# A mixture-of-experts block behind cross-attention: k_stack loads issued earlier, and expert weights loaded in pieces of 128 numbers

## The chip, the core and the metric

The kernel runs on one core of a Trainium2 chip. The metric is the device time of one execution in microseconds (us), the median of several runs. The core has a matrix engine (TensorE, in the profile PE, with its weight loads as PEld), VectorE (DVE), ScalarE (ACT), GpSimd (POOL) and SyncE (SP), which here does nothing but issue DMAs. Each engine runs its own instruction stream in order and waits on semaphores; 16 DMA engines carry all transfers.

## The reference

The input x has 32 batches of 256 rows of 256 numbers, the context 32 batches of 256 rows of 192. Two layers are added to x in turn:

```python
q = (layernorm(x) @ q_w + q_b); k, v = split(ctx @ kv_w + kv_b)      # 16 heads of 16
x = x + softmax(q k^T / 4) v @ proj_w + proj_b
logits = layernorm(x) @ gate_w + gate_b                              # 64 experts, top 3, softmax of the three
pos = running count of each expert's tokens; valid = pos < 128       # per expert at most 128 tokens
h = gelu(rows of the expert @ w1[e] + b1[e])                         # 256 -> 1024
y = h @ w2[e] + b2[e]                                                # 1024 -> 256
x = x + sum over a token's experts of gate * y
```

All is float32. The expert weights are w1 (64, 256, 1024) and w2 (64, 1024, 256), 1 MB each per expert.

## The kernel before, in words

**Attention stage.** The 32 batches go through a pipeline written by hand. One round of it (`iteration`) handles batch b0 (projections), b1_ (row maxima of the scores), b2_ (exponentials and values), b3 (output projection, second layernorm) and b4 (routing). Each round has 16 steps, one for each head. Rounds 6 to 29 run in a hardware loop, the ones before and after it are written out. q and k are split into three bfloat16 parts each; the parts are stored to DRAM (`store_parts`, L360, DMA at L368) and loaded back so that six pairs of parts lie one below the other in `q_stack` and `k_stack` (`load_stack`, L330, three DMAs at L341 for each half of the heads). Each load waits until the old stack has been used (L336) and until the store has landed (L338). Two rows of `q_stack` take the negated row maxima (`load_neg`, L350, two DMAs of 4 KB at L357).

On TensorE, step s of a round has `scores_max` for b1_ (L460: q_stack and k_stack, two matmuls at L466) and then `scores_exp` for b2_ (L470, two matmuls at L476). At s = 0 and s = 8 the first waits for the six stack DMAs of its half (L463) and the second for the two DMAs of the maxima (L473). The last part of a round on SyncE, in the order of issue, is: the store of k_parts and `load_q(b0, 0)` (L403 to L405), `load_neg(b1_, 0)` (L407), `load_k(b0, 0)` (L409), the store of x1 (L413). The next round begins with `load_q(b1_, 1)`, which waits for the last `scores_exp` of the round.

**Expert stage.** After the last round the 64 experts follow one another. For each, GpSimd gathers the 128 rows of its tokens (`gather`, L1238, up to seven ahead) and at the end adds the scaled result to the output rows (`scatter`, L1247; each waits for the one before to land). SyncE loads w1 and w2 into two rings of four buffers, `w1r` and `w2r` (`load_in` L416, DMA L421; `load_out` L423, DMA L428), 1 MB each; `load_in` waits until the expert four before has used its w1, `load_out` until its w2 is used. `load_group` (L430) issues w1 of expert e + 1 and then w2 of expert e. Experts 0 to 3 are loaded during the last rounds of the attention stage. TensorE's order is `expert_in(e)` (L671, 16 matmuls of 128 columns at L679), `expert_turn(e + 1)` (L668, two transposes) and `expert_out(e - 1)` (L684: one matmul for the bias at L689, eight of 256 columns at L693). ScalarE applies the gelu (L834), VectorE turns and scales (L1065, L1083).

Of the kernel before, what the change touches and what calls it, by code (L numbers as in the profile page):

```python
# [40 lines left out]
P = 128  # L41
NB, S, D = 32, 256, 256
M, DC = 256, 192
NH, HD = 16, 16
E, CAP, HID, TOPK = 64, 128, 1024, 3
# [3 lines left out]
NK = D // P  # L49
# [12 lines left out]
RING = 4  # L62
GX = 8
YS = 4
NJ = HID // P
DMA = 16
# [17 lines left out]
def batch(pair, odd, lag):  # L84

    return Batch(pair + (odd - lag) // 2, (odd - lag) % 2)


def wait(engine, semaphore, value):

    if not isinstance(value, int) or value > 0:
        engine.wait_ge(semaphore, value)
# [21 lines left out]
def build(nc, x, ctx, q_w, q_b, kv_w, kv_b, proj_w, proj_b, gate_w, gate_b, w1, b1, w2, b2, out):  # L114
# [3 lines left out]
    with ExitStack() as stack:  # L118
        def sb(name, shape, dtype=F32):
            return stack.enter_context(nc.sbuf_tensor(name, shape, dtype))  # L120
# [7 lines left out]
        def sems(name, n=2):  # L128
            return [sem(f"{name}{i}") for i in range(n)]
# [80 lines left out]
        borrowed = sb("borrowed", [E, P])  # L210
        slot_tok = sb("slot_tok", [P, E], U32)
        b1T = sb("b1T", [P, NJ, E])
        w1r = [sb(f"w1r{r}", [P, HID // D, NK, D]) for r in range(RING)]
        w2r = [sb(f"w2r{r}", [P, NJ, D]) for r in range(RING)]
        b2_raw = sb("b2_raw", [P, D])
        b2_parts = sb("b2_parts", [P, D], F32R)
        picks = sb("picks", [P, E], F32R)
# [16 lines left out]
        hT, gxT = [], []  # L234
# [14 lines left out]
        y_all = [bank[:].rearrange("p a t -> p (a t)")[:, 0:D] for bank in (wd_ps, av_ps)]  # L249
# [34 lines left out]
        w1_in, w2_in = sems("w1_in", RING), sems("w2_in", RING)  # L284
# [7 lines left out]
        def settle(engine):  # L292

            engine.sem_inc(pace, 1)
# [10 lines left out]
        def _(sp):  # L305
# [24 lines left out]
            def load_stack(b, hf, stack, dram, runs, stored):  # L330

                p = b.parity
                cols = slice(hf * HALF * S, (hf + 1) * HALF * S)
                heads = slice(hf * HALF, (hf + 1) * HALF)

                wait(sp, st_p, b.n * NH - 2 * NH + (hf + 1) * HALF)  # L336
                settle(sp)
                wait(sp, stored[p], (b.half + 1) * DMA)  # L338
                settle(sp)
                for blk, part, parts in runs:  # L340
                    sp.dma_start(stack[p][blk * HD:(blk + parts) * HD, heads, :].rearrange("r h t -> r (h t)"),  # L341
                                 dram[p][part * HD:(part + parts) * HD, cols]).then_inc(stack_in[p][hf], DMA)

            def load_q(b, hf):
                load_stack(b, hf, q_stack, q_dram, Q_RUNS, q_out)

            def load_k(b, hf):
                load_stack(b, hf, k_stack, k_dram, K_RUNS, k_out)

            def load_neg(b, hf):  # L350

                p = b.parity
                heads = slice(hf * HALF, (hf + 1) * HALF)
                for i, (part, done) in enumerate(((neg1, neg1_s), (neg2, neg2_s))):
                    wait(sp, done, b.n * 2 + hf + 1)
                    settle(sp)
                    sp.dma_start(q_stack[p][ROWS + i:ROWS + i + 1, heads, :].rearrange("r h t -> r (h t)"),  # L357
                                 part[:]).then_inc(neg_in[p][hf], DMA)
# [13 lines left out]
            def iteration(pair, odd):  # L372
                b0, b1_, b2_, b3, b4 = (batch(pair, odd, lag) for lag in range(5))
                nxt = batch(pair, odd, -2)
                p = b0.parity
                if b1_.valid:
                    load_q(b1_, 1)
                    load_k(b1_, 1)
                if isinstance(b1_.n, int) and b1_.n >= NB:
                    for e in preload[b1_.n - NB]:  # L380
                        load_in(e, e)
                        load_out(e, e)
                if nxt.valid and (not isinstance(nxt.n, int) or nxt.n >= 2):
                    wait(sp, xn_s, b0.n * NT + NT)
                    settle(sp)
                    sp.dma_start(xb[p][:], x_t[nxt.n]).then_inc(x_in[p], DMA)
                    wait(sp, cT_p, b0.n + 1)
                    settle(sp)
                    sp.dma_start(cb[p][:], ctx_t[nxt.n]).then_inc(c_in[p], DMA)
                if b2_.valid:  # L390
                    wait(sp, x1_s, b2_.n - 1)
                    settle(sp)
                    sp.dma_start(xr[p][:], x_t[b2_.n]).then_inc(xr_in[p], DMA)
                    load_neg(b2_, 1)
                if b0.valid:
                    store_parts(b0, q_dram, q_parts, q1_s, qp_s, q_out)
                if b4.valid:
                    wait(sp, rg_s, b4.n + 1)
                    wait(sp, rx_s, b4.n * NT + NT)
                    settle(sp)  # L400
                    sp.dma_start(rows_dram[bass.ts(b4.n, S), :].rearrange("(t p) n -> p t n", p=P),
                                 rows[p][:]).then_inc(rows_out[p], DMA)
                if b0.valid:  # L403
                    store_parts(b0, k_dram, k_parts, k1_s, kp_s, k_out)
                    load_q(b0, 0)  # L405
                if b1_.valid:
                    load_neg(b1_, 0)  # L407
                if b0.valid:
                    load_k(b0, 0)  # L409
                if b3.valid:  # L410
                    wait(sp, x1_s, b3.n + 1)
                    settle(sp)
                    sp.dma_start(out_rows[bass.ts(b3.n, S), :].rearrange("(t p) n -> p t n", p=P),  # L413
                                 x1[:]).then_inc(x1_out[b3.parity], DMA)

            def load_in(e, r):  # L416

                if not isinstance(e, int) or e >= RING:
                    wait(sp, h_p, (e - RING) * 2 + 2)
                    settle(sp)  # L420
                sp.dma_start(w1r[r][:], w1[e].rearrange("(c p) (s n) -> p s c n", p=P, n=D)).then_inc(w1_in[r], DMA)  # L421

            def load_out(e, r):  # L423

                if not isinstance(e, int) or e >= RING:
                    wait(sp, y_p, e - RING + 1)
                    settle(sp)
                sp.dma_start(w2r[r][:], w2[e].rearrange("(j p) n -> p j n", p=P)).then_inc(w2_in[r], DMA)  # L428

            def load_group(use, final=False):  # L430

# [6 lines left out]

            preload = ((0,), (1, 2), (3,), ())
            ramp_up(iteration, FIRST, 1)  # L440
            ramp_up(iteration, 1, 2 * LOOP_FROM)
            steady(sp, iteration)
            ramp_down(iteration)

# [8 lines left out]
        def _(pe):  # L453
            mm, tr = nc.tensor.matmul, nc.tensor.transpose
# [188 lines left out]
            for j in range(NJ):  # L643
                last = tr(st_ps[0][:].rearrange("p a t -> p (a t)")[:, j * E:(j + 1) * E],
                          b1n[:, j * P:(j + 1) * P], ident[0:E, 0:E])
            last.then_inc(b1_p, 1)

            for c in range(NK):
                last = mm(st_ps[1][:, 0], vb_cols[:, c, :], wp[:, c, :], start=(c == 0), stop=(c == NK - 1))
# [21 lines left out]
            def expert_in(use, r):  # L671

                e, p, w = use * GX + r, r % 2, r % RING
                wait(pe, gxT_s, e + 1)
                wait(pe, w1_in[w], use * (2 * DMA) + (1 + r // RING) * DMA)
                wait(pe, h_s, (e - 1) * NJ)
                for j in range(NJ):
                    for c in range(NK):
                        last = mm(h_ps[p][j // 4][:].rearrange("p a t -> p (a t)")[:, (j % 4) * CAP:(j % 4 + 1) * CAP],  # L679
                                  w1r[w][:, j // 2, c, (j % 2) * P:(j % 2 + 1) * P], gxT[p][:, c, :], start=(c == 0), stop=(c == NK - 1))  # L680
                    if j % 4 == 3:
                        last.then_inc(h_p, 1)

            def expert_out(use, r):  # L684

                e, p, w = use * GX + r, r % 2, r % RING
                wait(pe, pick_s, e + 1)
                wait(pe, y_s, e - 1)
                mm(y_all[p], pick[p][:], b2_parts[:], start=True, stop=False)  # L689
                wait(pe, h_s, e * NJ + NJ)  # L690
                wait(pe, w2_in[w], use * (2 * DMA) + (1 + r // RING) * DMA)
                for j in range(NJ):
                    last = mm(y_all[p], hT[p][:, j, :], w2r[w][:, j, :], start=False, stop=(j == NJ - 1))  # L693
                last.then_inc(y_p, 1)

            def group(use, first=False, final=False):
# [26 lines left out]
            with pe.Fori(1, E // GX - 1) as use:  # L723
                group(use)
            group(E // GX - 1, final=True)
            expert_out(E // GX - 1, GX - 1)


# [564 lines left out]
```

## Time and profile before

| | before |
|---|---|
| median of 3 runs | 1313.07 us (1312.51 to 1313.9) |
| time of the profiled execution | 1320.82 us |
| its span | 1319.1 us |
| TensorE matmuls busy | 1228.0 us, 93% |
| VectorE, ScalarE, GpSimd busy | 58%, 51%, 52% |
| mean granted clock of TensorE | 0.974 |
| DMA queue of SyncE | 249,680 packets, 253.78 MB, 64.3% of 16 engines |
| DMA queue of GpSimd | 12,288 packets, 18.88 MB, 6.4% |

The page cuts the span into 40 slices:

```profile
PE   3689999999999999999999995699999999999997
PEclk9889999999999999999999986799999999999999
DMA  4636556465655646566564536499999999999992
GB/s 120 148 99 166 160 159 176 136 175 141 170 163 156 174 138 172 143 169 165 157 173 127 148 119 228 146 320 329 326 326 322 328 316 329 323 332 320 329 305 52
```

A digit is a tenth of the slice (9 is 90% or more), a slice is 33 us. The first 24 slices are the attention stage, the last 15 the expert stage, with a change-over in between. PEclk is the clock granted to TensorE in tenths of 2.4 GHz, DMA the mean busy share of the 16 DMA engines, GB/s what they moved.

### The profile page before, as it was taken

The page shows a single profiled execution, that of the slowest core. Times are in us where ns is not written, and L with a number is a line of the kernel's source. Part 1 is how long each engine was busy: PE and PEld are TensorE (multiplying, and loading weights), DVE is VectorE, ACT ScalarE, POOL GpSimd, SP SyncE. Part 2 cuts the span into 40 slices and gives each one's busy share as a digit, 9 for nine tenths or more (in the row PEclk, how much of TensorE's full clock was granted, in tenths as well). Part 3 has the DMA queues.
Part 4 walks back from the last instruction along what each step waited for, and adds up shares of the span by engine and source line. Part 5 has one row for each costly group of instructions (what it writes and reads, how often), then busy time and mean ns, then how long its engine had stood idle before and what let it go on. Part 6 is the DMA issues. An engine that isn't in the chain of part 4 may idle for free. (4 is left out here: it accounts for less than half of the span.)

```text
span 1319.1 us, 34391 instructions
## 1 busy us (share of the span) xinstructions
PE 1228.0 (93%) x10259; PEld 1025.7 (78%) x10259; DVE 767.0 (58%) x2422; ACT 667.9 (51%) x1636; POOL 679.5 (52%) x1073
## 2 busy tenths in 40 slices
PE   3689999999999999999999995699999999999997
PEld 2467777777777777777777763699999999999997
DVE  3458988988989898898989786211212121111111
ACT  4266767666666766767666652223232323232322
POOL 4335667676666766666676623434343433333322
PEclk9889999999999999999999986799999999999999
DMA  4636556465655646566564536499999999999992
GB/s 120 148 99 166 160 159 176 136 175 141 170 163 156 174 138 172 143 169 165 157 173 127 148 119 228 146 320 329 326 326 322 328 316 329 323 332 320 329 305 52
DMA packets 262020, 273.32 MB, mean 207 GB/s; under 512 B 16208, under 2 KB 247376, under 8 KB 261968
## 3 DMA queue, kind: packets, MB, share of 16 engines
q1 hardware_dynamic: 249680, 253.78, 64.3%
q0 software_dynamic: 12288, 18.88, 6.4%
q8 instruction: 28, 0.46, 0.1%
q14 instruction: 24, 0.20, 0.0%
HBM read 219.65 MB, written 52.43 MB: 206 GB/s over the span
## 5 line engine op out<-in xcount | busy, mean ns | idle before, releaser
L887 DVE TENSOR_REDUCE mx<-sm_ps 128x2 f32<-128x512 f32 x512 | 340.6, 682 | 63.8 <-PE sm_ps L466 61.2
L762 ACT ACTIVATE prob<-st_ps 128x512 f32<-128x512 f32 x512 | 293.2, 594 | 56.9 <-PE st_ps L476 54.6
L1247 POOL DMA_INDIRECT out<-prob,idx x64 | 101.9, 1592 | 254.1 <-DVE prob L1083 130.1
L466 PE MATMUL sm_ps<-k_stack,q_stack 96*128 96x256 bf16 x1024 | 201.8, 280 | 28.0 <-DMA k_stack<-k_dram 26.1
L476 PE MATMUL st_ps<-q_stack,k_stack 98*128 98x256 bf16 x1024 | 197.6, 275 | 1.2 <-DMA q_stack<-neg 0.7
L834 ACT ACTIVATE prob<-st_ps,b1c 128x128 f32<-128x128 f32 x256 | 73.1, 368 | 159.1 <-PE st_ps L679 159.1
L834 ACT ACTIVATE prob<-sm_ps,b1c 128x128 f32<-128x128 f32 x256 | 73.0, 369 | 157.4 <-PE sm_ps L679 157.4
L466 PEld LDWEIGHTS sm_ps<-k_stack,q_stack 96*128 96x128 bf16 x1024 | 81.7, 99 | 80.4 <-issue 44.1
L489 PE MATMUL av_ps<-prob,v_ones 128*32 128x256 f32 x2048 | 140.5, 393 | 0.0
L1067 DVE TENSOR_SCALAR pick<-picks 128x128 fp32r (+1 forms) x64 | 14.5, 227 | 195.4 <-PE wd_ps L693 97.7
L679 PEld LDWEIGHTS sm_ps<-prob,w1r 128*128 128x128 f32 x1024 | 121.1, 194 | 2.5 <-DVE prob L1065 0.9
L679 PE MATMUL sm_ps<-prob,w1r 128*128 128x128 f32 x1024 | 121.4, 277 | 0.5 <-DVE prob L1065 0.5
L679 PEld LDWEIGHTS st_ps<-prob,w1r 128*128 128x128 f32 x1024 | 119.3, 192 | 2.4 <-DVE prob L1065 0.8
L679 PE MATMUL st_ps<-prob,w1r 128*128 128x128 f32 x1024 | 119.6, 275 | 0.5 <-DVE prob L1065 0.5
L693 PE MATMUL wd_ps<-w2r,prob 128*128 128x256 f32 x512 | 115.7, 379 | 0.0
L693 PE MATMUL av_ps<-w2r,prob 128*128 128x256 f32 x512 | 115.7, 379 | 0.0
L476 PEld LDWEIGHTS st_ps<-q_stack,k_stack 98*128 98x128 bf16 x1024 | 99.3, 98 | 17.6 <-ACT prob L762 1.9
L693 PEld LDWEIGHTS wd_ps<-w2r,prob 128*128 128x128 f32 x512 | 95.1, 190 | 11.6
L693 PEld LDWEIGHTS av_ps<-w2r,prob 128*128 128x128 f32 x512 | 95.0, 190 | 11.6
L489 PEld LDWEIGHTS av_ps<-prob,v_ones 128*32 128x32 f32 x2048 | 54.1, 110 | 50.4 <-issue 22.3
L1120 POOL TENSOR_SCALAR q_parts<-left 128x512 bf16<-128x512 f32 x32 | 19.9, 620 | 110.0 <-DVE left L868 110.0
L732 ACT ACTIVATE turned<-wd_ps 128x512 f32<-128x512 f32 x64 | 38.1, 595 | 52.4 <-PE wd_ps L625 48.1
(179 smaller groups left out, 2229.8 us busy)
## 6 DMA issues: line engine op xcount, KB each, us to landing
w1r<-in_L_ffn_w SPq DMA_DIRECT2D x64, 1024.0 KB, 7.7
w2r<-in_L_ffn_w SPq DMA_DIRECT2D x64, 1024.0 KB, 7.3
q_dram<-q_parts SPq DMA_DIRECT2D x32, 384.0 KB, 2.8
k_dram<-k_parts SPq DMA_DIRECT2D x32, 384.0 KB, 3.2
q_stack<-q_dram SPq DMA_DIRECT2D x64, 192.0 KB, 3.5
k_stack<-k_dram SPq DMA_DIRECT2D x64, 192.0 KB, 3.2
rows_dram<-rows SPq DMA_DIRECT2D x32, 320.0 KB, 2.5
xb<-in_x SPq DMA_DIRECT2D x32, 256.0 KB, 3.7
```

The costliest lines, as they stand in the source:

```text
L466: last = mm(sm_ps[h % 2][:, t], q_stack[p][0:ROWS, h, t * P:(t + 1) * P], k_stack[p][0:ROWS, h, :], start=True, stop=True)
L476: last = mm(st_ps[h % 2][:, c], k_stack[p][0:ROWS_M, h, c * P:(c + 1) * P], q_stack[p][0:ROWS_M, h, :], start=True, stop=True)
L489: last = mm(av_ps[32 * j:32 * (j + 1), quad % 2], v_ones[b.parity][:, c, 4 * quad + j, :], prob[quad % 2][:, j, c, :], start=(c == 0), sto ...
L679: last = mm(h_ps[p][j // 4][:].rearrange("p a t -> p (a t)")[:, (j % 4) * CAP:(j % 4 + 1) * CAP], w1r[w][:, j // 2, c, (j % 2) * P:(j % 2 ...
L693: last = mm(y_all[p], hT[p][:, j, :], w2r[w][:, j, :], start=False, stop=(j == NJ - 1))
L732: nc.scalar.activation(o, i, ACT.Copy).then_inc(done, 1)
L762: nc.scalar.activation(prob[quad % 2][:, s % 4], st_ps[s % 2][:], ACT.Exp, scale=float(HD) ** -0.5).then_inc(prob_s, 1)
L834: nc.scalar.activation(hT[p][:, j, :], h_ps[p][j // 4][:].rearrange("p a t -> p (a t)")[:, (j % 4) * CAP:(j % 4 + 1) * CAP], ACT.Gelu, bia ...
L887: v.tensor_reduce(mx[b1_.parity][:, :, s], sm_ps[s % 2][:], AX.X, ALU.max).then_inc(mx_s, 1)
L1067: v.tensor_scalar(pick[p][:], picks[:, bass.ds(e, 1)].to_broadcast([P, P]), 1.0, None, ALU.mult).then_inc(pick_s, 1)
L1120: g.tensor_scalar(parts[:, order[1]], left[:], 0.0, 1.0, ALU.add, ALU.mult).then_inc(done, 1)
L1247: g.indirect_dma_start(out_rows[:, :], bass.IndirectOffsetOnAxis(ap=idx[r][:], axis=0), y[r % YS], None, compute_op=ALU.add).then_inc(y_ou ...
```

## The change

In SyncE's round, `load_k(b0, 0)` stands ahead of `load_neg(b1_, 0)`. The loads of w1 and w2 are cut so that each contiguous run in DRAM is 128 numbers (512 bytes) where it was 256 (1,024 bytes); the buffers are laid out to match, w2 is loaded with two DMAs of 512 KB, one for each half of its columns, and its semaphore counts accordingly. The matmul at L693 reads its moving operand as two runs of 128 numbers.

```diff
-        w1r = [sb(f"w1r{r}", [P, HID // D, NK, D]) for r in range(RING)]
-        w2r = [sb(f"w2r{r}", [P, NJ, D]) for r in range(RING)]
+        w1r = [sb(f"w1r{r}", [P, NJ, NK, P]) for r in range(RING)]
+        w2r = [sb(f"w2r{r}", [P, NK, NJ, P]) for r in range(RING)]
@@ iteration (SyncE)
                     load_q(b0, 0)
+                if b0.valid:
+                    load_k(b0, 0)
                 if b1_.valid:
                     load_neg(b1_, 0)
-                if b0.valid:
-                    load_k(b0, 0)
@@ load_in
-                sp.dma_start(w1r[r][:], w1[e].rearrange("(c p) (s n) -> p s c n", p=P, n=D)).then_inc(w1_in[r], DMA)
+                sp.dma_start(w1r[r][:], w1[e].rearrange("(c p) (s n) -> p s c n", p=P, n=P)).then_inc(w1_in[r], DMA)
@@ load_out
-                sp.dma_start(w2r[r][:], w2[e].rearrange("(j p) n -> p j n", p=P)).then_inc(w2_in[r], DMA)
+                for c in range(NK):
+                    sp.dma_start(w2r[r][:, c], w2[e].rearrange("(j p) n -> p j n", p=P)[:, :, c * P:(c + 1) * P]).then_inc(w2_in[r], DMA)
@@ expert_in
-                                  w1r[w][:, j // 2, c, (j % 2) * P:(j % 2 + 1) * P], gxT[p][:, c, :], start=(c == 0), stop=(c == NK - 1))
+                                  w1r[w][:, j, c, :], gxT[p][:, c, :], start=(c == 0), stop=(c == NK - 1))
@@ expert_out
-                wait(pe, w2_in[w], use * (2 * DMA) + (1 + r // RING) * DMA)
+                wait(pe, w2_in[w], use * (4 * DMA) + (1 + r // RING) * (2 * DMA))
                 for j in range(NJ):
-                    last = mm(y_all[p], hT[p][:, j, :], w2r[w][:, j, :], start=False, stop=(j == NJ - 1))
+                    last = mm(y_all[p], hT[p][:, j, :], w2r[w][:, :, j, :], start=False, stop=(j == NJ - 1))
```

## Rows read from the trace of the kernel before

**Rows 1.** Busy time by stretch: one of the attention, one of the expert stage.

```profile
core 0: us, PE busy (x) PEld busy (x) DVE busy (x) ACT busy (x) POOL busy (x), PEclk, DMA share, GB/s
600.00:700.00 100.00, 97.27 (x939) 76.15 (x939) 88.41 (x272) 68.69 (x151) 65.62 (x114) 1.00 0.56 153
1000.00:1100.00 100.00, 100.00 (x696) 94.39 (x695) 19.15 (x66) 32.00 (x112) 38.57 (x42) 1.00 1.03 323
```

**Rows 2.** Chain of waits, 840 to 960 us: start, us, what. One expert.

```profile
862.24 0.22 PE wa_ps L668 x2
862.46 0.12 PE wd_ps L689
862.58 3.45 PE wd_ps L693 x16
866.03 3.57 PE sm_ps L679 x32
```

**Rows 3.** SyncE's waits, 860 to 1300 us: us in total, times, longest.

```profile
SPq L294 <- PE av_ps L693: 89.7, 29, 6.9
```

**Rows 4.** DMA view, 1000 to 1100 us: packets, MB, share; issues, KB, us to landing.

```profile
q1 hardware_dynamic: 28046, 28.28, 85.7%
q0 software_dynamic: 2549, 3.99, 17.0%
...
w1r<-in_L_ffn_w SPq DMA_DIRECT2D x14, 1024.0 KB, 7.8
```

**Rows 5.** DMA view, 1002 to 1003.5 us: weight packets of 1,024 bytes alone.

```profile
DMA packets 526, 0.54 MB, mean 358 GB/s; under 512 B 1, under 2 KB 526, under 8 KB 526
```

**Rows 6.** DMA view, 445.2 to 446.2 us: the q_parts store, packets of 512 bytes.

```profile
DMA packets 557, 0.29 MB, mean 285 GB/s; under 512 B 0, under 2 KB 557, under 8 KB 557
```

**Rows 7.** DMA view, 460.78 to 461.08 us: mostly the context load, 768 bytes.

```profile
DMA packets 133, 0.10 MB, mean 336 GB/s; under 512 B 3, under 2 KB 133, under 8 KB 133
```

**Rows 8.** DMA view, 1003.5 to 1005 us: a scatter among the weights.

```profile
q0 software_dynamic: 124, 0.11, 54.2%
q1 hardware_dynamic: 229, 0.22, 46.3%
```

**Rows 9.** Timeline: the first loads with a wait, and the last result.

```profile
843.03 5.38 SPq L421 DMA_DIRECT2D w1r<-in_L_ffn_w  x2
...
1311.22 0.48 DVE L1083 TENSOR_SCALAR prob<-av_ps,gcol 128x256 f32<-128x256 f32 x1 [3.09 <-PE av_ps L693]
```

**Rows 10.** Timeline of SyncE in one round, and the page's landing time.

```profile
448.12 0.37 SPq L368 DMA_DIRECT2D k_dram<-k_parts  x1
448.86 1.44 SPq L341 DMA_DIRECT2D q_stack<-q_dram  x3
450.50 1.45 SPq L357 DMA_DIRECT2D q_stack<-neg  x2
452.15 1.25 SPq L341 DMA_DIRECT2D k_stack<-k_dram  x3
...
k_dram<-k_parts SPq DMA_DIRECT2D x32, 384.0 KB, 3.2
```

**Rows 11.** What line 466 waited for, 100 to 750 us: us, times.

```profile
  DMA k_stack<-k_dram: 14.6, 27
```

**Rows 12.** Timeline of TensorE in the same round.

```profile
456.04 0.39 PE L466 MATMUL sm_ps<-k_stack,q_stack 96*128 96x256 bf16 x2 [0.41 <-DMA k_stack<-k_dram]
```

**Rows 13.** Timeline: the one time that line 476 waited for the maxima.

```profile
783.85 2.00 SPq L357 DMA_DIRECT2D q_stack<-neg  x2
...
788.75 0.39 PE L476 MATMUL st_ps<-q_stack,k_stack 98*128 98x256 bf16 x2 [0.69 <-DMA q_stack<-neg]
```

**Rows 14.** Busy time before and after a wait of 2.08 us at 759.

```profile
755.50:759.00 3.50, 1.89 (x17) 1.58 (x15) 1.67 (x3) 1.57 (x3) 1.36 (x3) 1.00 0.83 237
759.00:766.00 7.00, 6.54 (x38) 3.81 (x39) 3.33 (x9) 2.47 (x5) 1.43 (x2) 0.51 0.48 125
```

## The prediction, as it was written before the result was known

> **What bounds the kernel now.** I read the stage windows first. Both stages are TensorE's: in the attention stage (to about 780 us) its matmuls are busy 97% of a stretch, and in the expert stage (from 837 us) 100% [rows 1]. But in the expert stage the DMA column stands at 1.03 with 323 GB/s: two resources are full at once, and the question of this change is how far the second is behind the first. The chain of waits of that stage holds TensorE alone: 0.22 (turn) + 0.12 (bias) + 3.45 (eight 256-column matmuls of line 693) + 3.57 (sixteen 128-column ones of line 679) = 7.36 us an expert, with no gap [rows 2]. SyncE's own waits say the same from the other side: it waits for TensorE to free a weight buffer, four rows like the one shown (82 to 90 us each, 115 waits) [rows 3]. So TensorE is ahead by a hair and the DMA follows it. How small the reserve is shows in the DMA view of 1000 to 1100 us: a 1 MB load lands 7.8 us after its issue while one is issued every 3.7 us, so two are always in flight; the two queues' shares are 85.7% and 17.0% of the 16 engines [rows 4].
>
> **The price of a packet.** In the stretch 1002 to 1003.5 us the engines carry weight packets of 1,024 bytes alone: 526 in 1.5 us on 16 engines is 16 x 1500 / 526 = 45.6 ns each [rows 5]. An expert's two matrices are 2 MB, 2,048 such packets, 128 an engine: 5.84 us. GpSimd's queue (gather and scatter) takes 17.0 us of each engine in 100 us [rows 4], in which 100 / 7.36 = 13.6 experts go by: 1.25 us an expert. They don't run beside the others: where the scatter is in (1003.5 to 1005 us), its share is 54.2% and that of the weights falls to 46.3% [rows 8]. So the DMA needs 5.84 + 1.25 = 7.09 us of TensorE's 7.36. The reserve is 0.27 us an expert.
>
> **Weights in pieces of 512 bytes.** The same 2 MB becomes 4,096 packets, 256 an engine. The kernel before has packets of 512 bytes in one place, the store of q_parts: 557 in 1 us, 28.7 ns each [rows 6]. These go to DRAM; weights come from it. The nearest load has rows of 768 bytes (the context): 133 packets in 0.3 us, 36.1 ns [rows 7]. From there to 45.6 ns at 1,024 bytes is 9.5 ns for 256 bytes, and one step further down gives 26.6 ns at 512. So the bounds are 26.6 and 28.7; I take 28.0, nearer the row that has the size itself. Weights: 256 x 28.0 = 7.17 us; with the gathers and scatters 8.42 us an expert (bounds 8.06 and 8.60). That is over 7.36, so the bound changes hands: TensorE will wait for weights in nearly every expert.
> The added 1.06 us times 64 is not the loss, because four ring buffers let TensorE now trail the loads. I count from the DMA. The first load that must wait for a buffer (expert 4) is issued at 843.0 us [rows 9]. Sixty experts are left. A store of 48 packets an engine (1.4 us) lands 3.2 us after its issue [rows 10], so 1.8 us are fixed. The last w2 lands at 843.0 + 1.8 + 60 x 8.42 = 1350.0. Then eight matmuls (3.45, [rows 2]) and from the last result (1311.2, [rows 9]) to the end of the span 7.9 us: 1361.3, against 1319.1: **+42.2 us**. Set equal, this sum gives the break-even: 7.72 us an expert. Below it the ring hides everything, above it each 0.1 us costs 6 us. Both bounds lie above it (+20.6 and +53.0).
> The Trainium skill speaks against this step. "DMA: Bandwidth & Descriptors", section Specifications, names 512 bytes as the least size for line rate, and its section "Why small descriptors are slow (HBM only)" has about 3 cycles of overhead a packet beside one per 32 bytes: 19 cycles instead of half of 35. By that ratio (an estimate from the page) the weights would need 6.3 us instead of 5.84, 7.6 with the other queue, and nothing would be lost. Rows 5 and 6 don't agree with it: half the bytes take 63% of the time, not 54%.
> Other parts of this edit: w2 takes two DMAs instead of one. SyncE issues them while it otherwise waits (339 us of waits in 440, [rows 3]), and their extra completion packets are 4 bytes. Cost nothing; if the issue were late, the loads already queued cover it. The moving operand of line 693 now comes in two pieces of 128 columns. If TensorE paid as for two matmuls of 128, each would take 2 x 3.57/16 = 0.446 instead of 3.45/8 = 0.431, so 0.12 us an expert [rows 2]; it can't gain, since the columns are the same. I take nothing: TensorE has 1 us to spare. Line 680 reads the same columns from another place: nothing. The preload of experts 0 to 3 grows from about 23 to 29 us of engine time, spread from 775 to 837 us; first needed at 837. Covered.
>
> **k_stack ahead of the negated maxima.** In each round TensorE's first scores wait for k_stack: 14.6 us in 27 rounds, 0.54 each, 0.41 in the one shown [rows 11, 12]. There SyncE issues the two loads of the maxima at 450.5 and the three of k_stack at 452.15 [rows 10]. Moved up, load_k brings its own wait along: the k_dram store, issued at 448.12, lands 3.2 us later, 451.3, and SyncE, free at 450.4, stands still for it, with the maxima, the x1 store and the next load_q queued behind. So k_stack is issued at about 451.4, 0.75 us sooner: its wait (0.41 to 0.54) goes. **What is late next** are the maxima: the second is then issued at about 453.65 and line 476 wants it right after line 466's two matmuls, 455.85. I have no landing row for it. From below, the cheapest it could be is nothing late at all; from above, the one time TensorE waited for it (788.75) it had been issued at the end of a 2.00 us pair begun at 783.85, about 3.5 us before [rows 13], which would make 457.1, 1.3 us late. These are 4 KB transfers, the smallest on the queue, so I take 2.3 us (0.1 to 0.2 late): 0.25 us won a round, 7 us in 27. Bounds: 14.6 won, or 0.8 lost a round, 22 lost; the upper end would need each of them to be as slow as the one at 785. At the end of the rounds a wait of about 2 us for k_stack is followed by the clock falling from 1.00 to 0.51 [rows 14]; the 0.75 us may spare one or two such falls, within the same bounds. I take **-7 us** for the whole edit.
>
> **Sum.** 1319.1 + 42.2 - 7 = 1354.3 us of span. The profiled execution took 1320.8 us against a median of 1313.07 for the runs, so I apply the difference: 1313.1 + 35.2 = 1348 us.
>
> **The rivals.** (A) *The reserve is enough.* If a 512-byte load packet costs 25 ns or less, or the gathers cost less than their records say, an expert needs under 7.72 us, TensorE stays the bound, and only the reorder counts: 1313 - 7 = 1306 (the side other than mine). It decides at 25.3 ns (256 x 25.3 + 1.25 = 7.72). Against it: the line through the two load rows ends at 26.6 and the row with the size itself at 28.7 [rows 5 to 7]; for it: 1.3 ns below the lower bound is not far. The page's rule ends here too. With a reorder worth nothing it is 1313. (B) *The source side is dearer*: every piece now comes from another place in DRAM than the one before, where rows of before read 1,024 together. At 30.3 ns a piece, as far above 28.0 as the store row stands over the load line, 9.0 us an expert: 844.8 + 540 + 11.3 = 1396, +77 - 7, 1383. No row shows it. (C) *The clock.* TensorE will stand idle about 1 us in 8.4. Here it fell after a wait of 2 us in one piece [rows 14]. At 1.2 GHz TensorE needs 14.7 us an expert, so it is the bound again as soon as more than 2 us in each expert are at the low level; ten experts wholly there cost 63 us. Against it: a TensorE that falls behind is busy without a break, and the waits come in two pieces of half a microsecond. (D) *The pieces are merged* to 1,024 bytes again: for w1 and w2 each piece's neighbour in the buffer is from another row, so no. 1306.
>
> **How the numbers follow.** Weights bound by the DMA, 8.0 to 8.9 us an expert: 0.72, 1325 to 1376. B 0.10, C 0.04, A 0.12, D 0.02. Range: from 1320 (the lower bound of the packet with most of the reorder's gain) to 1386. About 0.2% is what can be told from no change: faster 0.11, same 0.03 (A with a reorder worth nothing), slower 0.86.
>
> **What would show it.** The expert stage: period 8.4 instead of 7.36, TensorE busy 86 to 88% with waits for w1r and w2r, SyncE no longer waiting for TensorE, weight packets of 512 bytes at 27 to 29 ns, some 285 GB/s. The attention stage: no waits of line 466 for k_stack, small ones of line 476 for the maxima. I am wrong if the stage keeps 7.36, if line 476 waits over 0.5 us a round, or if the clock leaves 1.00.

## The result and the profile after

| | before | after |
|---|---|---|
| median of the runs | 1313.90 us (7 runs) | 1306.48 us (7 runs) |
| ratio of the runs, 95% interval | | 0.9922 [0.9906, 0.9939] |
| time and span of the profiled execution | 1320.82, 1319.1 | 1300.11, 1298.4 |
| packets on SyncE's queue, MB | 249,680, 253.78 | 381,776, 253.78 |

The kernel is 0.8% faster where the prediction had it 2.7% slower. It came out at the time of rival A, 1306 us. The two profiled executions lie at the opposite edges of their kernels' runs (1320.8 where the runs before took 1312.5 to 1320.3, and 1300.1 where those after took 1300.1 to 1307.7), so their difference of 20.7 us is more than the change.

Busy time by stretch, kernel after (columns as in [rows 1]):

```profile
600.00:700.00 100.00, 99.11 (x971) 76.91 (x972) 90.16 (x282) 71.76 (x158) 69.64 (x126) 1.00 0.62 166
...
1000.00:1100.00 100.00, 100.00 (x702) 94.57 (x701) 20.04 (x70) 31.45 (x111) 38.23 (x41) 1.00 1.13 329
```

Against [rows 1] two things moved. In the attention stage TensorE is busy 99.1% instead of 97.3%. In the expert stage it is at 100% as before, at the same pace, but the DMA column has gone from 1.03 to 1.13, still further over the whole of 16 engines. The chain of waits, kernel after, 840 to 864 us:

```profile
841.58 0.22 PE wa_ps L669 x2
841.80 0.12 PE wd_ps L690
841.92 3.45 PE wd_ps L694 x16
845.38 3.57 PE sm_ps L680 x32
```

It is [rows 2] to the hundredth: 7.36 us an expert, no wait for weights, and the moving operand in two runs costs nothing. SyncE still waits for TensorE (kernel after, 860 to 1280 us):

```profile
SPq L294 <- PE av_ps L694: 78.9, 28, 5.2
SPq L294 <- PE wd_ps L694: 75.3, 28, 3.1
SPq L294 <- PE sm_ps L680: 38.0, 22, 2.3
SPq L294 <- PE st_ps L680: 35.6, 21, 2.3
```

That is 228 us in a stretch of 420, where it was 339 in 440 [rows 3]: the loads are later than before, but still ahead of TensorE. How a share of 113% is possible is the DMA view of a stretch with weight packets alone, 1000 to 1000.9 us, kernel after:

```profile
DMA packets 611, 0.31 MB, mean 348 GB/s; under 512 B 0, under 2 KB 611, under 8 KB 611
...
q1 hardware_dynamic: 611, 0.31, 114.6%
```

611 packets in 0.9 us on 16 engines are one every 23.6 ns on each, while their records last 1.146 x 0.9 x 16 / 611 = 27.0 ns each. The records of one engine overlap by 13%: a record lasts 27.0 ns, and the next packet comes after 23.6. The store of 512-byte pieces, in the same trace (458.1 to 459.1 us), still goes at 16 x 1000 / 558 = 28.7 ns:

```profile
DMA packets 558, 0.29 MB, mean 286 GB/s; under 512 B 0, under 2 KB 558, under 8 KB 558
```

In the attention stage the wait of line 466 (now 467) for k_stack, 14.6 us in 27 rounds before [rows 11], has gone but for 0.2 us here and two waits of 1.4 us together in the last rounds. TensorE's waits, kernel after, 100 to 700 us:

```profile
PE wd_ps L626 <- POOL rows L1137: 3.0, 16, 0.3
PE wd_ps L626 <- issue: 1.4, 8, 0.2
PE sm_ps L467 <- DMA k_stack<-k_dram: 0.2, 1, 0.2
```

SyncE in one round, kernel after (the counterpart of [rows 10]), and TensorE where it begins the next:

```profile
483.81 0.37 SPq L368 DMA_DIRECT2D k_dram<-k_parts  x1
484.54 1.44 SPq L341 DMA_DIRECT2D q_stack<-q_dram  x3
487.03 1.23 SPq L341 DMA_DIRECT2D k_stack<-k_dram  x3
488.46 1.45 SPq L357 DMA_DIRECT2D q_stack<-neg  x2
490.28 0.41 SPq L413 DMA_DIRECT2D out<-x  x1
```
```profile
491.15 0.38 PE L467 MATMUL sm_ps<-k_stack,q_stack 96*128 96x256 bf16 x2
491.39 0.39 PE L477 MATMUL st_ps<-q_stack,k_stack 98*128 98x256 bf16 x2
```

k_stack is issued 3.2 us after the store of k_parts instead of 4.0, after the stop that the prediction named (from 485.98 to 487.03). The maxima are issued behind it, the second at about 489.2, and line 477 starts 2.2 us later without a wait.

Over the whole stage the rounds can be read off the stores of k_parts, 32 of them (first and last start):

```profile
L368 SPq DMA_DIRECT2D k_dram<-k_parts x32: 360/367/372, 29.8 to 750.5; - x32
```
```profile
L368 SPq DMA_DIRECT2D k_dram<-k_parts x32: 360/367/373, 28.7 to 733.2; - x32
```

The first is the kernel before, 720.7 us for 31 rounds, the second the one after, 704.5.

### The profile page after: what moved, and what is told of

Same layout as the page of the kernel before. It is cut to its first block and busy times, and to the rows that moved or that the text cites. A ratio compares the mean times of both kernels' runs of the same rounds, so it can differ in the third digit from the quotient of the medians.

```text
span 1298.4 us, 34567 instructions
## 1 busy us (share of the span) xinstructions
PE 1223.0 (94%) x10259; PEld 1021.0 (79%) x10259; DVE 773.5 (60%) x2422; ACT 670.3 (52%) x1636; POOL 672.1 (52%) x1073
## 3 DMA queue, kind: packets, MB, share of 16 engines
q1 hardware_dynamic: 381776, 253.78, 68.9%
## 5 line engine op out<-in xcount | busy, mean ns | idle before, releaser
L888 DVE TENSOR_REDUCE mx<-sm_ps 128x2 f32<-128x512 f32 x512 | 340.1, 681 | 44.0 <-PE sm_ps L467 42.2
```

What stands on the lines that cost most here:

```text
L888: v.tensor_reduce(mx[b1_.parity][:, :, s], sm_ps[s % 2][:], AX.X, ALU.max).then_inc(mx_s, 1)
```

## The experiments

**Each half alone, and both again.** e1 is the kernel before with this edit and nothing else:

```diff
+                if b0.valid:
+                    load_k(b0, 0)
                 if b1_.valid:
                     load_neg(b1_, 0)
-                if b0.valid:
-                    load_k(b0, 0)
```

> The kernel before with load_k ahead of load_neg; weights as before. Theory 1 (the reorder is the whole gain, the pieces are free because a 512-byte load packet really costs the engines less than 25.3 ns): 1306 us, 0.992 of before, no waits of line 466 for k_stack between 100 and 700 us. Rival (the pieces take part in the gain, by the end of the attention stage or by shorter landings of w2): 1309 to 1311 us.

Measured: 1303.46 us, 0.9900 [0.9881, 0.9919]. e2 is the changed kernel with the old order:

```diff
-                if b0.valid:
-                    load_k(b0, 0)
                 if b1_.valid:
                     load_neg(b1_, 0)
+                if b0.valid:
+                    load_k(b0, 0)
```

> The changed kernel with the old order of load_neg and load_k; weights in pieces of 128 numbers. Theory 1: 1313 to 1314 us, as before, period of the expert stage 7.36 us with the DMA record share at 1.12 to 1.14. Rival: 1309 to 1311. By the prediction's step (28 ns a packet) it would have been 1355.

Measured: 1315.16 us, 0.9995 [0.9978, 1.0012]. e3 is the changed kernel without an edit.

> The changed kernel again, beside its two halves on the same chip. Theory 1: the same as the reorder alone within 1 us, 1306. Rival: 2 to 4 us below the reorder alone.

Measured: 1300.67 us, 0.9887 [0.9868, 0.9906]. What line 466 or 467 waited for between 100 and 700 us, in e2 and then in e1:

```profile
  DMA k_stack<-k_dram: 13.0, 25
```
```profile
  DMA k_stack<-k_dram: 0.4, 2
```

The reorder is the whole gain. The pieces alone are no change: their interval holds 1 and is 0.34% wide, where the prediction had 42.2 us, 3.2%, for them. Whether they add anything to the reorder can't be told: e3 is 2.8 us under e1, but the intervals overlap, and the same code as e3 gave 0.9922 at first. The stores of k_parts say the same: 716.5 us for 31 rounds in e2, 704.4 in e1, 705.2 in e3. The kernel before had 720.7 in its profile, 4.2 more than e2 in the same order; that is one part of the 20.7 us that the change didn't make. Some 2.5 us of it lie in the last two of these rounds. There TensorE waited 1.69 us for k_stack in the kernel before, and its granted clock was 0.50 behind that wait:

```profile
735.30:738.70 3.40, 3.40 (x25) 1.63 (x23) 1.07 (x5) 1.47 (x4) 3.13 (x5) 0.50 0.62 159
```

In e2 it stayed at 1.00 up to 780 us. (The fall of [rows 14] comes after the last of the stores.) Where the rest of the difference between these two profiles comes from is open.

**The pieces halved again.** e4 is the changed kernel with weights in pieces of 64 numbers, each DMA cut in two:

```diff
-                sp.dma_start(w1r[r][:], w1[e].rearrange("(c p) (s n) -> p s c n", p=P, n=P)).then_inc(w1_in[r], DMA)
+                for h in range(2):
+                    cut = slice(h * (P // 2), (h + 1) * (P // 2))
+                    sp.dma_start(w1r[r][:, :, :, cut], w1[e].rearrange("(c p) (s n) -> p s c n", p=P, n=P)[:, :, :, cut]).then_inc(w1_in[r], DMA)
...
+                    for h in range(2):
+                        first = c * P + h * (P // 2)
+                        sp.dma_start(w2r[r][:, c, :, first - c * P:first - c * P + P // 2],
...
```

> The changed kernel with the weights in pieces of 64 numbers (256 bytes), twice as many DMAs of half the size. If the cost of a load packet at full load is a fixed part plus a part by bytes (45.6 or less at 1,024 bytes, 23.5 at 512, so about 13 at 256), an expert needs 512 x 13.3 + 1.2 = 8.0 us, over the break-even of 7.72: 60 x 0.3 = 17 us over the changed kernel, 1324. If the records of packets are the cost (18 ns at 256 bytes), 10.4 us an expert and some 1470 us. The Trainium skill, DMA: Bandwidth & Descriptors, section Specifications, has a read-modify-write below 512 bytes: more than either.

Measured: 1404.48 us, 1.0671 [1.0647, 1.0695], 104 us over e3. The bound has changed hands, as the prediction had described it for 128 numbers. Busy time of 1000 to 1100 us, and TensorE's waits from 900 to 1200 us, e4:

```profile
1000.00:1100.00 100.00, 83.69 (x553) 75.89 (x554) 14.81 (x51) 25.15 (x88) 30.84 (x33) 0.98 1.14 255
```
```profile
PE sm_ps L685 <- DMA w1r<-in_L_ffn_w: 23.1, 15, 2.2
PE st_ps L685 <- DMA w1r<-in_L_ffn_w: 21.7, 15, 2.1
```

and the DMA view of 1000 to 1100 us:

```profile
q1 hardware_dynamic: 88050, 22.28, 98.8%
```

22.28 MB are 10.6 experts of 2.097 MB, 9.4 us each. The prediction's sum gives 60 x (9.4 - 7.72) = 101 us for it, and 104 were measured: given the time of the loads, the sum and its break-even hold; what was put into them for 512 bytes did not. The size that I expected here was wrong as well: 8.0 us by a fixed part and one by bytes, 10.4 by the records. The packets' real cost lies between the two.

**The cost of a packet by itself.** e5, e6 and e7 have pieces of 256, 128 and 64 numbers in a stage where TensorE has half as much to do, so that the loads set the pace. They leave out half of the products in both matmuls and the scatters of the results, so their results are not the layer's, and their times are compared with each other only. Each is one run, with k_stack issued first:

```diff
-                    for c in range(NK):
+                    for c in range(1):
...
-                for j in range(NJ):
+                for j in range(0, NJ, 2):
...
-                g.indirect_dma_start(out_rows[:, :], bass.IndirectOffsetOnAxis(ap=idx[r][:], axis=0), y[r % YS], None,
-                                     compute_op=ALU.add).then_inc(y_out, DMA)
+                pool.sem_inc(y_out, DMA)
```

> Weights in pieces of 256 numbers (1,024 bytes), new order of k_stack. Left out: half of the matmuls of expert_in and expert_out (so TensorE needs about 3.9 us an expert) and all scatters of results. The expert stage then goes at the pace of the loads. If a packet's rate of before (45.6 ns) is its cost: 128 x 45.6 = 5.84 plus 0.4 for the gather, 6.2 us an expert. If the engines can do more when always fed (42 ns): 5.8.

> The same with pieces of 128 numbers (512 bytes). Theory 1 (23.5 ns): 256 x 23.5 = 6.02 + 0.4 = 6.4 us an expert. The prediction's 28.0 ns: 7.6 us; its lower bound of 26.6: 7.2 us.

> The same with pieces of 64 numbers (256 bytes). A fixed part plus a part by bytes (13.3 ns): 7.2 us an expert. By the records (18 ns): 9.6 us. A read-modify-write below 512 bytes: over 12 us.

DMA view of 900 to 1000 us, SyncE's and GpSimd's queue, in e5, e6 and e7:

```profile
q1 hardware_dynamic: 35587, 35.88, 101.0%
q0 software_dynamic: 864, 2.95, 7.2%
```
```profile
q1 hardware_dynamic: 63687, 32.24, 106.9%
```
```profile
q1 hardware_dynamic: 94855, 24.01, 106.0%
```

The loads do set the pace: in these 100 us SyncE never waits for a buffer, and TensorE waits for weights. Busy time in e5 and e6, and the largest row of TensorE's waits in e6:

```profile
900.00:1000.00 100.00, 74.91 (x467) 62.59 (x468) 24.88 (x88) 36.91 (x136) 19.86 (x35) 1.00 1.08 388
```
```profile
900.00:1000.00 100.00, 67.53 (x415) 55.90 (x413) 22.16 (x77) 33.69 (x125) 17.36 (x30) 1.00 1.13 348
PE st_ps L680 <- DMA w1r<-in_L_ffn_w: 10.0, 8, 1.5
```

SyncE issues nearly without a pause there, so its issue could be the pace instead. But the same three DMAs of an expert take it much less in the changed kernel (first) than in e6 (second), which points to a full queue as what stretches them in e6:

```profile
1003.83 0.61 SPq L421 DMA_DIRECT2D w1r<-in_L_ffn_w  x1
1007.60 1.36 SPq L429 DMA_DIRECT2D w2r<-in_L_ffn_w  x2
```
```profile
1005.84 1.76 SPq L421 DMA_DIRECT2D w1r<-in_L_ffn_w  x1
1007.77 4.29 SPq L429 DMA_DIRECT2D w2r<-in_L_ffn_w  x2
```

The MB give 17.1, 15.4 and 11.4 experts in 100 us: **5.84, 6.50 and 8.73 us** an expert. The gathers take 7.2 / 17.1 = 0.42 of it. That leaves 42.3 ns for a packet of 1,024 bytes (5.42 / 128), 23.8 for one of 512 (6.08 / 256), 16.2 for one of 256. So 512 bytes cost 23.8 and not 28.0, which is theory 1 (6.4 expected). It agrees with the 23.6 of the changed kernel, where no gather has to be taken off. This is the cost where the rate is even. e6 has slower stretches, from 850 to 900 and from 1100 to 1150 us:

```profile
q1 hardware_dynamic: 29585, 14.98, 100.7%
```
```profile
q1 hardware_dynamic: 29020, 14.69, 98.4%
```

That is 7.0 and 7.1 us an expert, while e5 keeps 387 to 388 GB/s throughout. What slows the loads there is not known. Over 850 to 1150 us the mean of e6 is 6.70 us, or 24.5 ns a packet: still under the 25.3 at which the prediction decides. Put into the prediction's sum, the even rate gives 256 x 23.8 + 1.25 = 7.34 us an expert, under the break-even of 7.72 and just under TensorE's own 7.36. The same holds for the reserve of the kernel before: 128 x 42.3 + 1.25 = 6.66, 0.7 us and not 0.27.

e7 missed: 8.73 us (8.5 in each of the next two 100 us) where 7.2 was expected for a fixed part and one by bytes, 9.6 by the records, and over 12 for a read-modify-write; nothing as dear as the last is seen. Two variants test why: e9 loads each matrix with one DMA in pieces of 64 numbers instead of two and four DMAs (the pieces also lie in another order in the buffer); e10 goes to the other side, with w1 in rows of 1,024 numbers. Their loads:

```diff
+                sp.dma_start(w1r[r][:].rearrange("p j h c n -> p (j h) c n"), w1[e].rearrange("(c p) (s n) -> p s c n", p=P, n=P // 2)).then_inc(w1_in[r], DMA)
+                sp.dma_start(w2r[r][:], w2[e].rearrange("(j p) (s n) -> p s j n", p=P, n=P // 2)).then_inc(w2_in[r], DMA)
```
```diff
+                sp.dma_start(w1r[r][:], w1[e].rearrange("(c p) n -> p c n", p=P)).then_inc(w1_in[r], DMA)
```

> The stage without scatters and with half the matmuls, weights in pieces of 64 numbers, but each matrix with one DMA (before: two for w1, four for w2); line 680 reads its 128 numbers in the order in which they then lie. With six DMAs an expert took 8.2 us, where 256 packets more at the 4.5 ns that the step from 1,024 to 512 bytes cost for each would give 6.4 + 1.15 = 7.5. If the number of DMAs makes the difference: 7.5. If each piece of 256 bytes costs more than that, whoever issues it: 8.2.

> The same stage with w1 in rows of 1,024 numbers (4,096 bytes), w2 in pieces of 256. 48 packets an engine fewer than with 256 numbers for both. At 4.5 ns a packet: 5.82 - 0.22 = 5.6 us an expert. If the cost goes by the bytes alone from 1,024 up: 5.8.

DMA view of 900 to 1000 us in e9 and e10:

```profile
q1 hardware_dynamic: 101590, 25.91, 114.0%
```
```profile
q1 hardware_dynamic: 23419, 37.51, 98.5%
```

12.4 and 17.9 experts: 8.09 and 5.59 us. So fewer DMAs win 0.64 us of the 2.23 between e6 and e7, and the rest stays. (The 8.2 that the expectation gives for six DMAs is too low; the views have 8.5 to 8.7.) By packets on an engine for an expert, the runs stand at 80: 5.59, 128: 5.84, 256: 6.50, 512: 8.09 (e9). A packet more costs 5.2 ns, 5.2 ns, and at last 6.2. The last figure is not firm: with e6's 6.70 and e9's 8.0 over the longer stretch the steps are 5.2, 6.7 and 5.2. So a packet more costs 5 to 7 ns, and that the last step is dearer isn't shown. Whether the extra DMAs of e7 cost in SyncE's issue or in the engines is open.

**How late the maxima may come.** e8 puts them behind the store of x1:

```diff
-                if b1_.valid:
-                    load_neg(b1_, 0)
                 if b3.valid:
                     wait(sp, x1_s, b3.n + 1)
                     settle(sp)
                     sp.dma_start(out_rows[bass.ts(b3.n, S), :].rearrange("(t p) n -> p t n", p=P),
                                  x1[:]).then_inc(x1_out[b3.parity], DMA)
+                if b1_.valid:
+                    load_neg(b1_, 0)
```

> The changed kernel with the loads of the maxima moved once more, behind the store of x1, so some 0.6 us later. If the maxima land 2.3 us after issue or sooner, they then come up to 0.6 us late: waits of line 477 of 0.2 to 0.6 us a round, 5 to 15 us more than the changed kernel. If they have slack beyond that (landing in 1.8 us or less): no waits and the same time.

Measured, one run: 1308.83 us, 8 over e3's median and only 1 over the slowest run of the changed kernel, so the time alone says little. The stores of k_parts say more: 712.9 us for 31 rounds against 705.2 in e3, 0.25 us a round, with the wait where it was expected. TensorE's waits between 100 and 700 us, and one round of SyncE and of TensorE, e8:

```profile
PE st_ps L477 <- DMA q_stack<-neg: 6.4, 16, 0.5
```
```profile
494.28 1.46 SPq L357 DMA_DIRECT2D q_stack<-neg  x2
...
497.20 0.39 PE L477 MATMUL st_ps<-q_stack,k_stack 98*128 98x256 bf16 x2 [0.47 <-DMA q_stack<-neg]
```

The second of the two DMAs begins at about 495.05, TensorE goes on at 497.20: from issue to use it takes 2.15 us. In the changed kernel there are 2.2. The slack that the reorder leaves them is nothing to speak of, and it is enough.

**A lighter DMA in the full kernel.** e11 is the reorder with w1 in rows of 1,024 numbers (the load of e10), e12 the code of e1 once more, both on one chip.

> The full kernel with the new order of k_stack and w1 in rows of 1,024 numbers. Theory 1 (the expert stage is TensorE's with any of these pieces, period 7.36): the same as the reorder alone. If a lighter DMA shortens the change-over or the tail: 2 to 4 us less.

> The reorder alone once more, beside the former: 0.989 to 0.991 of before.

Measured: e11 1302.33 us, 0.9907 [0.9883, 0.9931]; e12 1304.65, 0.9920 [0.9902, 0.9938]. e12 lies at the slow edge of what was expected of it (0.989 to 0.991). No difference between the two can be told: as long as TensorE is the bound, a DMA with more to spare wins nothing. No version beats the changed kernel by more than the runs scatter.

## Why the prediction was wrong, step by step

- **The bound before**, TensorE with the DMA close behind: held. The reserve was given as 0.27 us an expert and is 0.7. The rate of the 1,024-byte packets was taken from a stretch where the engines weren't always fed (45.6 ns at a share of 102.1%; fed without a break 42.3 at 108% in all, e5).
- **The step that failed** is "So the bounds are 26.6 and 28.7; I take 28.0, nearer the row that has the size itself". The packet costs 23.8 ns, outside both bounds. The upper bound was the rate of a store, and stores of this size do go at 28.7 ns, in the changed kernel too; the loads don't. The lower one was a line through two load rows, carried on to a size that neither has: twice the row at 768 bytes less the row at 1,024. The one at 1,024 bytes was too dear by 3.3 ns, and this alone made the answer lower. What made it too high is the row at 768, a mixed stretch of 0.3 us: it gave 36.1, where halfway between 42.3 and 23.8 is 33.1 (an estimate from e5 and e6, as no run has this size alone), and the line counts this error twice. Set right at 1,024 alone, it would have ended at 29.9. That it ended near the duration of the record (27.0) is chance. The views of rows 5 and 7 also had, in this order:

```profile
q1 hardware_dynamic: 526, 0.54, 102.1%
```
```profile
q1 hardware_dynamic: 133, 0.10, 107.9%
```

A share over 100% for one queue says that records overlap; the prediction didn't use it. 4.2 ns a packet, 256 packets, are 1.08 us an expert, and since the sum crossed its break-even, that is the whole sign: +42.2 became 0.
- The Trainium skill, "DMA: Bandwidth & Descriptors", section "Why small descriptors are slow (HBM only)", has about 3 cycles a packet, by which half the bytes take 19/35 = 54% of the time. The runs give 23.8 / 42.3 = 56%, so the trace agrees with it to two points, and the prediction had set it aside for a store row. Its section Specifications calls 512 bytes enough for line rate; by e5 and e6 such packets carry 11% less than those of 1,024 bytes (two packets of 23.8 ns against one of 42.3).
- **Break-even, the ring and the count of 60**: held, tested by e4 (101 us by the sum, 104 measured).
- **Two DMAs for w2; the two runs of the moving operand; the preload**: held, nothing of them is seen. **Gathers and scatters**, 1.25 us an expert: not tested by itself. e4 and e7 have the same loads with and without the scatters, 9.4 and 8.5 to 8.7 us; the sum has 0.83 between them.
- **The reorder**: right in its mechanism (k_stack's wait gone, SyncE's stop for the k_parts store, the maxima next), too small in its size: -7 us was taken, the ratios of e1 and e12 are 10 to 13 us. A round became 0.4 us shorter (716.5 against 704.4 for 31) and not 0.25, because the maxima come in time (2.15 us from issue to use where 2.3 was assumed, with 3.5 as the far bound).
- **Rival A** came true in its mechanism, a packet under 25.3 ns, and had 0.12. That it has the time as well (1306) is partly luck: its reorder was worth 7 us where e1 and e12 give 10 to 13, and the same code took 1300.7 in e3. Rival C: between 900 and 1200 us the granted clock stays at 1.00 in the changed kernel. It is lower where TensorE idles more, 0.98 in e4 and, with half the matmuls, 0.91 in e9 and 0.85 in e7. In e4 it cost little, as the loads alone explain 101 of the 104 us.

## What to carry to other kernels

Take the cost of a DMA packet from its rate in a stretch where the engines are fed without a break and in the same direction, and keep the overlap of the records in mind: a share over 100% says that the records are longer than the cost. A line carried on past its two rows doubles the error of the nearer one. Where a forecast hangs on one term's distance from a break-even (here 28.0 against 25.3 ns), the range of that term must come from more than two rows, and a rival on the other side deserves more than the 0.12 that it got. And when loads stand in one queue, order them by when the consumer asks for them: here a swap of two issues, with nothing less to do, gave 1%.

## What the runs showed that was not expected

- Load packets of 512 bytes follow one another at 23.6 ns on an engine while each is recorded as 27.0; the store of the same size takes 28.7. Whether the direction or the layout makes the difference was not tried.
- Packets of 512 bytes didn't keep their rate throughout: e6 takes 6.50 us an expert in one stretch and 7.0 or 7.1 in two others, with the same code and loads; those of 1,024 bytes in e5 keep theirs. Why is open.
- The DMA can be shown 113% busy for a whole stage without being the bound, with TensorE at 100%.
- From 512 to 256 bytes an expert's loads, with a gather among them, go from 6.50 to 8.09 us, and to 8.73 if they are also cut into six DMAs instead of two; a full kernel so cut is 6.7% slower.
